# Experts' slots as ten tiles of 128 rows in place of sixteen of 80, and the token norms a quad further ahead

## What was changed

The 1280 slots are held as ten tiles of 128 rows, so gathers, norms, transposes and scatters are ten instead of sixteen. An expert's 160 outputs no longer fill tiles of their own: they are computed in pieces of 32, 64, 96 or 128 rows, each at its rows of the tile's PSUM bank, 18 pieces in all instead of 16, over four banks instead of two. The norms of the gathered tokens are taken in the reads of quads 12 and 13 instead of 13 and 14, with the order on ScalarE and TensorE to fit, and the outputs go in parts of 2, 2, 2, 1, 1, 1 and 1 tiles. The biases b2 are laid out by slot.

```diff
-HALF = CAP // 2
+TILES = SLOTS // P
...
-        PARTS = ((0, 2), (2, 4), (4, 6), (6, 7), (7, 8))
-        KT = NE * 2
-        slot_idx = sb("slot_idx", [HALF, KT], I32)
-        xg = sb("xg", [HALF, KT, D])
-        g_st = sb("g_st", [HALF, KT, 6])
-        g_mv = sb("g_mv", [HALF, KT, 2])
-        g_y = sb("g_y", [HALF, KT])
-        g_h = sb("g_h", [HALF, KT])
-        g_t = sb("g_t", [HALF, KT])
-        g_b = sb("g_b", [HALF, KT])
-        r_st = sb("r_st", [HALF, KT, 6])
-        r_mv = sb("r_mv", [HALF, KT, 2])
-        r_y = sb("r_y", [HALF, KT])
-        r_h = sb("r_h", [HALF, KT])
-        r_t = sb("r_t", [HALF, KT])
-        r_b = sb("r_b", [HALF, KT])
-        xgn = sb("xgn", [HALF, KT, D])
+        PARTS = ((0, 2), (2, 4), (4, 6), (6, 7), (7, 8), (8, 9), (9, 10))
+        LOTS = ((0, 4), (4, 8), (8, 10))
+        KT = TILES
+        slot_idx = sb("slot_idx", [P, KT], I32)
+        xg = sb("xg", [P, KT, D])
...
-        y_e = sb("y_e", [HALF, KT, D])
-        b2_sb = sb("b2_sb", [P, NE, D])
+        y_e = sb("y_e", [P, KT, D])
+        b2_sb = sb("b2_sb", [P, KT, D])
...
-        g_bank = [ps_o[:], ps_b[:], ps_o[:], ps_b[:]]
+        g_bank = [ps_o[:], ps_b[:], ps_o[:]]
+        tile_bank = lambda j: (ps_s[0], ps_s[1], ps_b, ps_o)[j % 4][:, 0:D]
...
-                ks = range(half * NE, (half + 1) * NE)
+                ks = range(half * KT // 2, (half + 1) * KT // 2)
                 cs = slice(ks[0], ks[-1] + 1)
-                for lot in range(ks[0] // QUAD, ks[-1] // QUAD + 1):
-                    dve.wait_ge(gathered[lot], 16 * QUAD)
+                for lot, (first, end) in enumerate(LOTS):
+                    if first <= ks[-1] and end > ks[0]:
+                        dve.wait_ge(gathered[lot], 16 * (end - first))
...
-            def expert_read(e):
-
-                dve.wait_ge(ye_done, e + 3)
-                st = Steps(dve, ye_read, (e + 2) * YE)
-                st.did(v.tensor_tensor(y_e[:, 2 * e:2 * e + 2, :],
-                                       y_bank[e % 2][0:HALF, 0:2 * D].rearrange("p (n d) -> p n d", d=D),
-                                       b2_sb[0:HALF, e:e + 1, :].broadcast_to([HALF, 2, D]),
-                                       ALU.add))
+            def tile_read(j):
+
+                dve.wait_ge(tile_done, j + 1)
+                st = Steps(dve, ye_read, 2 * j)
+                st.did(v.tensor_tensor(y_e[:, j, :], tile_bank(j), b2_sb[:, j, :], ALU.add))
                 st.wait(dve_passed)
-                for t in range(2):
-                    st.did(v.bn_stats(out=r_st[:, 2 * e + t], in_=y_e[:, 2 * e + t]))
-
-            def experts_norm(part):
-
-                first_e, end_e = PARTS[part]
-                dve.wait_ge(ye_read, (end_e + 2) * YE)
-                ks = range(2 * first_e, 2 * end_e)
-                cs = slice(ks[0], ks[-1] + 1)
-                st = Steps(dve, res_step, first_e * 2 + part * 2)
-                for k in ks:
-                    st.did(v.bn_aggr(out=r_mv[:, k], in_=r_st[:, k]))
+                st.did(v.bn_stats(out=r_st[:, j], in_=y_e[:, j]))
+
+            def tiles_norm(part):
+
+                first, end = PARTS[part]
+                dve.wait_ge(ye_read, 2 * end)
+                cs = slice(first, end)
+                st = Steps(dve, res_step, first + part * 2)
+                for j in range(first, end):
+                    st.did(v.bn_aggr(out=r_mv[:, j], in_=r_st[:, j]))
                 dve.wait_ge(r_root, part + 1)
                 st.did(v.reciprocal(r_y[:, cs], r_h[:, cs]))
                 st.wait()
@@ -816,34 +813,39 @@
                                               ALU.mult, ALU.mult))
                 assert st.value == RES_STEPS[part]
 
-            def experts_add(part):
-                cs = slice(2 * PARTS[part][0], 2 * PARTS[part][1])
+            def tiles_add(part):
+                cs = slice(*PARTS[part])
                 dve.wait_ge(y_scaled, cs.stop)
                 v.tensor_tensor(y_e[:, cs], y_e[:, cs], xg[:, cs], ALU.add).then_inc(res_ready, 1)
 
-            over_out(STEPS2 // 2 - 2, 0)
-            over_out(STEPS2 // 2 - 2, 1, lambda: tokens_norm(0))
-            over_out(STEPS2 // 2 - 1, 0, lambda: tokens_norm(1))
+            over_out(STEPS2 // 2 - 2, 0, lambda: tokens_norm(0))
+            over_out(STEPS2 // 2 - 2, 1, lambda: tokens_norm(1))
+            over_out(STEPS2 // 2 - 1, 0)
             over_out(STEPS2 // 2 - 1, 1)
-            dve.sem_inc(ye_read, 2 * YE)
-            expert_read(0)
-            expert_read(1)
-            experts_norm(0)
-            expert_read(2)
-            experts_add(0)
-            expert_read(3)
-            experts_norm(1)
-            expert_read(4)
-            experts_add(1)
-            expert_read(5)
-            experts_norm(2)
-            expert_read(6)
-            experts_norm(3)
-            experts_add(2)
-            expert_read(7)
-            experts_norm(4)
-            experts_add(3)
-            experts_add(4)
+            tile_read(0)
+            tile_read(1)
+            tiles_norm(0)
+            tile_read(2)
+            tiles_add(0)
+            tile_read(3)
+            tiles_norm(1)
+            tile_read(4)
+            tiles_add(1)
+            tile_read(5)
+            tiles_norm(2)
+            tile_read(6)
+            tiles_add(2)
+            tiles_norm(3)
+            tile_read(7)
+            tiles_add(3)
+            tiles_norm(4)
+            tile_read(8)
+            tiles_norm(5)
+            tile_read(9)
+            tiles_add(4)
+            tiles_norm(6)
+            tiles_add(5)
+            tiles_add(6)
...
-            last = STEPS2 - 2
-            hidden_relu(last, 0)
-            over_root(last - 2, 0)
-            hidden_relu(last + 1, 1)
-
-
             def evict_tokens(lot):
+                first, end = LOTS[lot]
                 act.wait_ge(gT_psum, lot + 1)
-                s.copy(xgT[:, lot * QUAD * HALF:(lot + 1) * QUAD * HALF],
-                       g_bank[lot][:, 0:QUAD * HALF]).then_inc(xgT_ready, 1)
+                s.copy(xgT[:, first * P:end * P], g_bank[lot][:, 0:(end - first) * P]).then_inc(xgT_ready, 1)
 
             def scale_tokens(half):
                 act.wait_ge(gnorm_step, (half + 1) * GNORM)
-                for k in range(half * NE, (half + 1) * NE):
+                for k in range(half * KT // 2, (half + 1) * KT // 2):
                     s.activation(xgn[:, k], xg[:, k], ACT.Identity, bias=g_b[:, k:k + 1],
                                  scale=g_y[:, k:k + 1]).then_inc(xgn_ready, 1)
 
             def expert_relu(e):
-                act.wait_ge(ye_done, e + 1)
                 for m in range(HC):
                     act.wait_ge(he_done, e * HC + m + 1)
                     s.activation(hid_e[e % 2][:, m, :], h_bank[m][:, 0:CAP], ACT.Relu,
                                  bias=b1_sb[:, e, m:m + 1]).then_inc(hid_e_ready, 1)
 
-            def scale_outputs(part):
+            def scale_tiles(part):
                 act.wait_ge(res_step, RES_STEPS[part])
-                for k in range(2 * PARTS[part][0], 2 * PARTS[part][1]):
-                    s.activation(y_e[:, k], y_e[:, k], ACT.Identity, bias=r_b[:, k:k + 1],
-                                 scale=r_y[:, k:k + 1]).then_inc(y_scaled, 1)
-
+                for j in range(*PARTS[part]):
+                    s.activation(y_e[:, j], y_e[:, j], ACT.Identity, bias=r_b[:, j:j + 1],
+                                 scale=r_y[:, j:j + 1]).then_inc(y_scaled, 1)
+
+            last = STEPS2 - 2
+            hidden_relu(last, 0)
             tokens_root(0)
+            over_root(last - 2, 0)
+            scale_tokens(0)
+            hidden_relu(last + 1, 1)
+            tokens_root(1)
             over_root(last - 1, 1)
-            scale_tokens(0)
-            tokens_root(1)
+            scale_tokens(1)
+            evict_tokens(0)
+            evict_tokens(1)
             over_root(last, 0)
-            scale_tokens(1)
-            for lot in range(4):
-                evict_tokens(lot)
+            evict_tokens(2)
             act.sem_inc(hid_e_ready, HC)
             expert_relu(0)
             over_root(last + 1, 1)
             for e in range(1, NE):
                 expert_relu(e)
-                if e in (3, 5, 7):
-                    experts_root(e // 2 - 1)
-                    scale_outputs(e // 2 - 1)
-            for part in (3, 4):
-                experts_root(part)
-                scale_outputs(part)
+                if e in (3, 5, 6, 7):
+                    part = (3, 5, 6, 7).index(e)
+                    tiles_root(part)
+                    scale_tiles(part)
+            for part in (4, 5, 6):
+                tiles_root(part)
+                scale_tiles(part)
...
             def tokens_T(lot):
-                pe.wait_ge(xgn_ready, (lot + 1) * QUAD)
+                first, end = LOTS[lot]
+                pe.wait_ge(xgn_ready, end)
                 wait(pe, xgT_ready, lot - 1)
```

(101 more changed lines are left out.)

## The program it belongs to

```python
def ffn(input, router_w, router_b, w1, b1, w2, b2, ow1, ob1, ow2, ob2):   # E = 8, C = 160, D = 128, H = 512
    xf = input.reshape(N, Dq)
    probs = jax.nn.softmax(xf @ router_w + router_b, axis=-1)
    eid = jnp.argmax(probs, axis=-1)
    onehot = jax.nn.one_hot(eid, E, dtype=xf.dtype)
    rank = (jnp.cumsum(onehot, axis=0)[jnp.arange(N), eid] - 1.0).astype(jnp.int32)
    valid = rank < C
    pos = jnp.where(valid, rank, 0)
    vmask = valid.astype(xf.dtype)[:, None]
    buf = jnp.zeros((E, C, Dq), xf.dtype).at[eid, pos].add(xf * vmask)
    h = jax.nn.relu(jnp.einsum('ecd,edh->ech', buf, w1) + b1[:, None, :])
    y = jnp.einsum('ech,ehd->ecd', h, w2) + b2[:, None, :]
    y_tok = y[eid, pos] * vmask
    yov = jax.nn.relu(xf @ ow1 + ob1) @ ow2 + ob2
    return y_tok + yov * (1.0 - vmask)

x = x + layernorm(attention(layernorm(x)))
x = x + layernorm(ffn(layernorm(x)))
```

## Where the time went without the edit

| what | value |
|---|---|
| time, median of 3 (lowest, highest) | 792.65 us (784.93, 792.72) |
| profiled execution, time and span | 789.41 us, 787.7 us |
| PE, DVE, ACT, POOL busy | 683.2, 579.6, 506.1, 475.2 us |
| chain that ended last | PE 51%, DVE 18%, issue 14%, ACT 5%, POOL 4%, DMA 3% |
| PE busy and granted clock, 720 to 730 us | 9.05 us, 1.00 |
| 730 to 740 us | 6.08 us, 0.83 |
| 740 to 750 us | 8.86 us, 0.83 |
| 750 to 760 us | 10.00 us, 1.00 |

### Its profile

How to read it: one execution, slowest core, us unless ns; L and a number is a source line. 1 busy time by engine, 2 the same in 40 slices (tenths; PEclk the granted TensorE clock), 3 DMA queues, 4 the chain that set the end, 5 groups by cost and what they waited for, 6 DMA issues and landing times.

```text
span 787.7 us, 20289 instructions
## 1 busy us (share of the span) xinstructions
PE 683.2 (87%) x5140; PEld 457.6 (58%) x5140; DVE 579.6 (74%) x2403; ACT 506.1 (64%) x1198; POOL 475.2 (60%) x784
## 2 busy tenths in 40 slices
PE   2579999989999999899999999999978699999690
PEld 0345656656666655566656656666544576777690
DVE  4368888888888788888887888888964374755650
ACT  2347777877778778777777777787754443434570
POOL 5237666666666666676666677666645677753033
PEclk9989999999999999999999999999987799999895
DMA  8322222322222222222222222222210896212120
GB/s 237 87 55 59 70 66 63 70 58 54 63 61 65 67 57 64 55 56 65 61 63 65 63 58 55 66 69 67 68 31 1 130 135 192 54 45 56 37 75 17
DMA packets 68399, 54.70 MB, mean 69 GB/s; under 512 B 12449, under 2 KB 63393, under 8 KB 68321
## 3 DMA queue, kind: packets, MB, share of 16 engines
q1 hardware_dynamic: 63328, 48.75, 27.2%
q10 hardware_dynamic: 1872, 3.80, 1.8%
q0 software_dynamic: 3120, 1.35, 1.0%
HBM read 11.24 MB, written 9.08 MB: 26 GB/s over the span
## 4 chain that ended last, share of the span: by engine, by line
PE 51%; DVE 18%; issue 14%; ACT 5%; POOL 4%; DMA 3%; SPq 1%; DVEq 1%; POOLq 0%; ACTq 0%
PE ps_s L1448 7%; PE ps_o L1378 6%; PE ps_s L1365 6%; PE ps_a L1350 6%; DVE ps_a L459 5%; PE ps_w L1297 4%; PE ps_w L1290 4%; PE ps_w L1438 3%; PE ps_a L1438 3%; DVE ln_st L497 3%; PE ps_o L1383 2%; DVE neg_max L459 2%; DMA x_sb<-in_x 2%; ACT probs L1093 2%; PE ps_b L1393 2%
## 5 line engine op out<-in xcount | busy, mean ns | idle before, releaser
L1093 ACT ACTIVATE probs<-ps_s 128x512 f32<-128x512 f32 x384 | 230.2, 610 | 75.0 <-PE ps_s L1365 74.8
L459 DVE CUSTOM_DVE_ANT_0 ps_a<-ps_a,mask_sb 128x256 f32<-128x256 f32 x512 | 207.4, 446 | 74.7 <-PE ps_a L1350 58.7
L1350 PE MATMUL ps_a<-k_diag,qT 128*128 128x512 f32 x384 | 184.5, 481 | 21.0 <-DVE neg_max L459 20.6
L917 POOL TENSOR_SCALAR_AFFINE_SELECT probs<-probs 128x512 f32<-128x512 f32 x256 | 157.0, 637 | 67.8 <-ACT probs L1093 67.8
L1365 PE MATMUL ps_s<-q_diag,kT 128*128 128x512 f32 x384 | 188.9, 494 | 3.7 <-DMA q_diag<-negT 1.8
L927 POOL TENSOR_SCALAR_AFFINE_SELECT probs<-probs 128x512 f32<-128x512 f32 x128 | 81.2, 634 | 71.9 <-ACT probs L1093 68.6
L1350 PEld LDWEIGHTS ps_a<-k_diag,qT 128*128 128x128 f32 x384 | 75.2, 196 | 41.5 <-DVE neg_max L459 35.4
L1365 PEld LDWEIGHTS ps_s<-q_diag,kT 128*128 128x128 f32 x384 | 73.2, 192 | 36.2 <-issue 16.5
L451 DVE TENSOR_REDUCE neg_max<-ps_a 128x4 f32<-128x512 f32 x128 | 87.5, 683 | 5.3 <-PE ps_a L1350 4.7
L1378 PE MATMUL ps_o<-probs,v_aug 128*32 128x256 f32 x1024 | 83.1, 397 | 0.4 <-POOL probs L917 0.4
L932 POOL DMA_INDIRECT slot_tok<-tok_id,slot_i x64 | 63.0, 985 | 19.0 <-issue 18.5
(11 more groups left out here) (140 smaller groups left out, 1207.9 us busy)
## 6 DMA issues: line engine op xcount, KB each, us to landing
k_diag<-kT SPq DMA_DIRECT2D x256, 64.0 KB, 2.0
q_diag<-qT SPq DMA_DIRECT2D x192, 64.0 KB
x_dram<-x_sb SPq DMA_DIRECT2D x1, 4096.0 KB, 32.2
out_x<-fin SPq DMA_DIRECT2D x16, 256.0 KB, 2.3
q_diag<-qT SPq DMA_DIRECT2D x64, 48.0 KB
w_sb<-in_w SPq DMA_DIRECT2D x8, 256.0 KB, 4.5
q_diag<-negT SPq DMA_DIRECT2D x64, 16.0 KB
slot_tok<-tok_id,slot_i POOLq DMA_INDIRECT x64, 9.9
```

What stands on the lines that cost most here:

```text
L459: last = v.tensor_tensor_reduce(i, i, mask_sb[:, 1, 0:T], -1.0, -NEG, ALU.add, ALU.min, neg_max[:, 1, h:h + 1])
L917: last = gp.affine_select(out=d, in_=d, compare_op=ALU.is_ge, fill=zero, base=1 - a, pattern=[[0, HG], [3 - 2 * a, P]], channel_multiplier ...
L1093: s.activation(o, i, ACT.Exp, scale=SM_SCALE).then_inc(exp_done, 1)
L1350: mm(bank, q, keys, start=k > 0, stop=True).then_inc(sa_done, 1)
```

## A guess before measuring

It took the bound to be how soon the experts' first matmul follows overflow and the last scatter is issued. TensorE's earlier end, 6.2 us, plus 6 us in the tail, from near 791, gave 779 us; 772 to 786 eight times in ten.

## On the chip

Run time went down by 1.2%.

The changed kernel took 777.99 us (median of four, 777.44 to 781.48) against 789.17 us for the kernel before (784.93 to 792.72), measured beside it: a ratio of 0.9878, 95% interval 0.9838 to 0.9918, or 1.2% faster. The ratio is estimated from the single executions, so it is not quite the quotient of the two medians; by its interval the gain is 0.8 to 1.6%. The profiled execution took 777.98 us, its span is 776.1 us instead of 787.7.

A forecast was written before the change was run, and what follows sets the result against it.

The forecast's parts named there:

- a level of 791: Whole kernel before the change: profiled execution 789.41 us, median 792.65, so the forecast started from near 791 us.
- The start of the experts: Behind the overflow stage: hidden(0) near 735.3 us, 6 us earlier, and expert 1's output at 741 instead of 749.05.
- the clock: TensorE at the experts' start: granted clock, 0.83 in 730 to 750 us before, should stay high as TensorE waits less.
- a shorter wait on quad 15's norm: At the experts' start, where that norm's root holds ScalarE: together with the higher clock, 2 us more off.
- The pieces: Experts' outputs on TensorE: 16 to 18 pieces, 16 more records at 0.109 us, 1.75 us lost; TensorE ends near 760.5.
- The tail: After TensorE's end: ten scatters and last parts of one tile save 6 us, last scatter ending near 765.9 instead of 778.03.
- keep up: GpSimd in the tail: follows the additions, the last near 764 us, with the last scatter ending near 765.9.
- The rest of the span: From the last scatter's issue to the kernel's end: the 9.7 us there were to stay.
- The other side: Experts' outputs: row-piece matmuls in one bank at half rate, 15.7 us more, for 795 us; slower by over 1% given 0.03.

## Afterwards

### Why the prediction was right, and where its steps missed

The forecast was 779 us, faster by more than 1%, with 772 to 786 us as the range; the kernel took 777.99 us, ratio 0.9878; as the interval reaches to 0.9918, that it is more than 1% faster is likely and not certain. The forecast took 12 us off a level of 791; the two traces are 11.6 us apart, and by the ratio of the times the gain is 9.6 us (6.5 to 12.8); the kernel before took 789.17 us beside the changed one, 2 us less than that level. The direction and the main mechanism were right, an earlier start of the experts and a shorter tail. That the sum came out so near is in part luck, as its terms missed both ways: from expert 1's output to TensorE's end it had 19.5 us and it took 21.19; from there to the end of the last scatter 5.4, and it took 5.86; against that the start was 0.6 us earlier and the end of the span 1.0 us sooner than forecast.

**The main cause.** The experts' first output started 8.5 us earlier, because two waits behind the overflow stage went away: TensorE no longer waits for the late token norms, nor for VectorE to be through with quad 15. That alone gives three quarters of the gain. Counted from the start of quad 12's outputs, so that differences in attention drop out, the end of the span came 11.33 us nearer. With sixteen tiles kept and only the token norms taken a quad further ahead it came 5.44 us nearer (ratio 0.995, interval 0.9924 to 0.9975). With, besides that, the semaphore that lets TensorE write the first experts' outputs counted up ahead of quad 15's norm instead of behind it, 8.36 us (ratio 0.9911, 0.9874 to 0.9948). The remaining 2.97 us are what the ten tiles add to that, net. These distances are of one trace each. The gains by the ratios hold them within their intervals, but don't separate the kernel with sixteen tiles and both waits gone from the changed one.

**The start of the experts.** The prediction had the first expert's hidden product near 735.3 us, 6 us early; it came at 734.79. It had expert 1's output at 741; it came at 740.37. It had the clock stay high: the granted clock was 1.00 from 720 to 760 us, where before it was 0.83 in 730 to 750, with TensorE busy for 6.08 of the 10 us in 730 to 740. The two parts of that hidden product took 0.78 and 0.54 us, against 1.09 and 1.08. Counted from quad 12's outputs, the first hidden product is 6.54 us nearer and the first output 2.00 more. Of these 2.00, 1.67 are the hidden products of the first two experts, which took 2.41 us instead of 4.08 (741.60 to 745.68), at the higher clock, and 0.33 is a wait:

```profile
744.61 1.07 PE L1550 MATMUL ps_a<-xgT,w_sb 128*128 128x160 f32 x4
...
746.01 1.95 PE L1561 MATMUL ps_s<-w_sb,hid_e 128*80 128x128 f32 x16 [0.33 <-DVEq L828]
```

The prediction took 2 us off for the clock and for a shorter wait on quad 15's norm. What it didn't see is that this wait would have grown. The kernel before let TensorE write the first output only when VectorE was through with quad 15, and the changed kernel doesn't: its first output starts at 737.20 us, while VectorE is at quad 15's addition only at 739.67. With sixteen tiles and the norms alone ahead, the wait showed as 3.1 us of idle TensorE; before, it was 0.3 us, as the hidden values came no sooner. So the forecast of the start holds because the change takes the wait away. Quad 15's norm is done sooner too, but not soon enough. The chain of waits of the kernel before had it in plain sight, VectorE's addition followed directly by the first output:

```profile
744.95 0.86 DVE y_sb L731 x3
745.81 0.02 issue
745.84 0.04 DVE fin L744
745.88 0.14 issue
746.01 1.95 PE ps_s L1561 x16
```

**The pieces.** The prediction charged 16 more records at 0.109 us, 1.75 us. From the first output to TensorE's end the experts took 24.36 us instead of 20.71, so the charge was 3.65 us: this term was half of what it should have been. With all 144 records made 128 rows high at row 0, which gives other outputs for the same work behind them, it was 22.60 us. So count and width cost 1.89 us, and 1.76 us come from the heights and row offsets together. Part of that is shown to be the height: in the changed kernel's chain of waits the four records of the hidden product after a piece of 32 or 64 rows take 0.74 us, though that piece stands at row 0 of its tile, and after one of 96 or 128 rows 0.55. The Trainium skill, on the page TensorEngine Tiling (Array Packing), section Tiling Modes, says that changing the tiling mode, not merely the tile, makes TensorE drain, and lists modes of 32, 64 and 128 columns. With that the trace agrees, as the rows of a piece are columns on TensorE: the 0.74 us appear after 32 and 64, and not after 96, which of these widths only 128 holds.

**The tail.** The prediction took 6 us from the time between TensorE's end and that of the last scatter's issue, and said that GpSimd would keep up. It was 5.86 us instead of 11.31, which is 5.45 us less. The reason is mainly the number of scatters. Each holds GpSimd for 0.91 us at 80 rows and 0.97 us at 128, with 0.30 between, so sixteen take 19.4 us and ten 12.7; before, the last eight started at 768.47 us or later. In both kernels with sixteen tiles and an earlier start the last scatter still ended 11.3 us behind TensorE. That the last parts hold one tile each, which the prediction also leaned on, is worth 0.3 us: with the last four tiles in parts of two the last scatter ended 6.18 us behind TensorE. No run had sixteen scatters in other parts. Between its first scatter and its last, GpSimd waited for VectorE twice in the kernel before, for 0.89 us and for 2.00 us ahead of the scatter at 768.47, where scatters back to back have 0.30 between; so from the same first scatter other parts could have won 2.3 us at most. What an earlier first scatter would give stays open.

```profile
761.90 0.91 POOL L1008 DMA_INDIRECT out_x<-y_e,slot_idx  x1 [0.89 <-DVE y_e L822]
```

And GpSimd did not quite keep up: the addition of tile 7 stands in VectorE's list behind the read of tile 9, so GpSimd waited 2.64 us, then issued three scatters back to back from 763.81 to 767.42 us, 2.7 us past the last addition. The prediction had 765.9.

**The rest of the span.** The prediction kept the 9.7 us between the last scatter's issue and the end. It was 8.7 us. This 1 us is a part of the gain that was not forecast, and its cause stays open.

**The other side.** The prediction's strongest case against was that matmuls into row pieces of one bank run at half the rate. They did not: expert 1's 24 records, pieces of 32 and 64 rows of which two of three stand at an offset, took 2.50 us (740.37 to 742.87), 0.104 each, against 0.109 before.

**The ten tiles by themselves.** With both waits gone already, the ten tiles come to + 3.48 us on TensorE (its end at 50.36 against 46.88 us from quad 12's outputs), - 5.46 us in the tail and - 0.99 us at the end. With the norms left at their old place the tiles give more, 5.49 us (ratio 0.9901, 0.9865 to 0.9936), as the experts' first output is then 2.70 us nearer, 1.84 of it by shorter norms and scaling. The two halves of the change overlap there, and their gains don't add: three quarters and one quarter hold only when the waits are taken away first.

### What to carry to other kernels

When a stage follows another, look for every wait that ends just ahead of its first instruction, and for those that end a little sooner: with the norms moved, a semaphore that had cost 0.3 us cost 3.1. Fewer and taller indirect transfers are cheap for GpSimd, whose time went by the transfer here (0.97 us for 128 rows, 0.91 for 80); in the tail they paid because GpSimd was the last to finish. When outputs are cut to fit taller tiles, count the changes between 32, 64 and full height as well as the pieces.

### What the runs showed of the hardware

- Heights of output pieces: behind a piece of 32 or 64 rows the next four hidden records took 0.74 instead of 0.55 us, behind one of 96 or 128 they did not. Heights and offsets together cost 1.76 us in this loop. It changes height 18 times (nine in each four experts, with 96 and 128 taken as one), so an estimate is 0.1 us a change.
- The end of the program: from the end of the last scatter's issue to the end of the span it was 9.7 us in each of the three kernels with sixteen gathers and scatters, and 8.7 us in each of the four with ten. The landing of the scatters accounts for none of it (in the median 2.1 or 2.2 us from issue with sixteen, 2.2 with ten). No run separates the number of these transfers from their height or from the rest that the tiles change, so the cause stays open.
